# The projection's bias: from a matmul on TensorE to additions into x on GpSimd

### Which function is being tuned?

```python
def reference(x, ctx, bias, wq, wk, wv, proj_w, proj_b, w_fc, b_fc, w_proj, b_proj):
    # x (4, 2048, 512), ctx (4, 77, 512), bias (4, 16, 2048, 77), 16 heads of 32
    n = layernorm(x)
    q, k, v = (n @ wq.T) * 32 ** -0.5, ctx @ wk.T, ctx @ wv.T        # split into heads
    attn = softmax(q @ k.T + bias)                                   # per head
    x = x + (attn @ v) @ proj_w.T + proj_b                           # the bias of the change
    n = layernorm(x)
    h = gelu(quant(n) @ quant(w_fc).T + b_fc)                        # hidden 2048
    return x + quant(h) @ quant(w_proj).T + b_proj
# quant: blocks of 32 share an exponent, 3 bits of mantissa
```

### What was edited?

GpSimd adds the projection's bias to the tiles of x, two tiles in each pass of its own loop over attention tiles 0 to 3, ahead of what else that pass holds. The bias comes as a tile of 128 equal rows, by one load from memory. An addition waits for the first layer norm of its tile, which reads x without the bias; `residual` waits for the addition. The matmul with `pick` goes from the projection, and the terms of this bias go from the split and from `b_rows`.

```diff
...
-    B_FC, B_PROJ, B_OUT, BS = 0, F // D, F // D + 1, F // D + 2
+    B_FC, B_OUT, BS = 0, F // D, F // D + 1
...
-        pick = sb("pick", [P, 2, P], BF16)
+        pick = sb("pick", [P, P], BF16)
         b_rows = sb("b_rows", [P, 2, D], BF16)
+        proj_b_rows = sb("proj_b_rows", [P, D], F32)
...
+        PROJ_B_AT = {0: (0, 1), 1: (2, 3), 2: (4, 5), 3: (6, 7)}
...
-                slots = [(k, 0, B_FC + k) for k in range(F // D)] + [(0, 1, B_PROJ), (1, 1, B_OUT)]
+                slots = [(k, 0, B_FC + k) for k in range(F // D)] + [(0, 1, B_OUT)]
...
-            load_b(proj_b, B_PROJ, 1)
             load_b(b_proj, B_OUT, 1)
             load_chunk(0, 0)
             load_chunk(0, 1)
             load_bias(1)
+            sp.dma_start(proj_b_rows[:], proj_b.rearrange("(r n) -> r n", r=1).to_broadcast([P, D])).then_inc(proj_b_loaded, 16)
...
-            for side in range(2):
-                nc.gpsimd.memset(pick[side * HD:side * HD + 3, side, :], 1.0).then_inc(ones_ready, 1)
-            pool.wait_ge(ones_ready, 3)
+            nc.gpsimd.memset(pick[0:3, :], 1.0).then_inc(ones_ready, 1)
+            pool.wait_ge(ones_ready, 2)
...
             quantize_weights(1)
+            def add_proj_b(t):
+
+                pool.wait_ge(proj_b_loaded, 16)
+                pool.wait_ge(xn_ready, t + 1)
+                nc.gpsimd.tensor_tensor(x_all[:, t, :], x_all[:, t, :], proj_b_rows[:], ALU.add).then_inc(x_biased, 1)
+
             for t in range(TILES):
+                for i in PROJ_B_AT.get(t, ()):
+                    add_proj_b(i)
                 if t >= 3 and t % 2:
                     rstd2((t - 3) // 2)
...
             def residual(t):
                 dve.wait_ge(pj_done, t + 1)
+                dve.wait_ge(x_biased, t + 1)
                 nc.vector.tensor_tensor(x_all[:, t, :], bank[PJ_BANK], x_all[:, t, :], ALU.add).then_inc(x2_ready, 1)
...
             def project_upper(t):
                 pe.wait_ge(o_hi_ready, t + 1)
                 at_least(pe, x2_ready, t)
-                nc.tensor.matmul(bank[PJ_BANK], pick[:, 0, :], b_rows[:, 1, :], start=True, stop=False)
                 for g in range(G):
-                    nc.tensor.matmul(bank[PJ_BANK], o_hi[:, g, :], wp_hi[:, g, :], start=False, stop=False)
+                    nc.tensor.matmul(bank[PJ_BANK], o_hi[:, g, :], wp_hi[:, g, :], start=g == 0, stop=False)
                     nc.tensor.matmul(bank[PJ_BANK], o_hi[:, g, :], wp_lo[:, g, :], start=False, stop=False)
...
```

More of the change, by code:

```diff
@@ L202, in xattn_ffn @@
         x2_ready = sem("x2_ready")
+        proj_b_loaded, x_biased = sem("proj_b_loaded"), sem("x_biased")
         wchunk_loaded = [[sem(f"wchunk_loaded{i}_{hf}") for hf in range(2)] for i in range(2)]
@@ L397, in split_b @@
             def split_b():
-                pool.wait_ge(b_loaded, 3 * 16)
+                pool.wait_ge(b_loaded, 2 * 16)
                 nc.gpsimd.tensor_copy(b_terms[:, 0, :], b_raw).then_inc(b_hi_ready, 1)
@@ L1012, in second_product @@
                     at_least(pe, y_ready, t if t < TILES - 2 else TILES - 2 if t == TILES - 1 else 0)
-                    nc.tensor.matmul(bank[D_BANKS[t]], pick[:, 1, :], b_rows[:, 1, :], start=True, stop=False)
+                    nc.tensor.matmul(bank[D_BANKS[t]], pick[:], b_rows[:, 1, :], start=True, stop=False)
                 if t < TILES - 1:
@@ L1119, in _ @@
                     pe.wait_ge(wp_lo_ready, 1)
-                    pe.wait_ge(b_rows_ready, 6 * 16)
-                    pe.wait_ge(ones_ready, 3)
+                    pe.wait_ge(b_rows_ready, 5 * 16)
+                    pe.wait_ge(ones_ready, 2)
                     project_upper(t - 1)
@@ L1157, in build_program @@
     (terms,), (hidden_terms,) = shapes[7][1], shapes[9][1]
-    b_scratch = nc.dram_tensor("b_scratch", (3, hidden_terms + 2 * terms), BF16, kind="Internal").ap()
+    b_scratch = nc.dram_tensor("b_scratch", (3, hidden_terms + terms), BF16, kind="Internal").ap()
     xattn_ffn(nc, *args, out, b_scratch)
```

### Where does the old version spend its time?

One profiled execution on the slowest core, in us unless ns is written; L12 is line 12 of the kernel. 1 busy time (PEld: TensorE's weight loads), 2 busy tenths in 40 slices (PEclk: granted clock), 3 DMA queues, 4 the chain that ended last, 5 costly groups with the idle time before them and its releaser, 6 DMA issues.

```text
span 204.1 us, 4043 instructions; the slowest of 8 cores (200.9 to 204.1 us)
## 1 busy us (share of the span) xinstructions
PE 183.2 (90%) x1084; PEld 129.8 (64%) x1096; DVE 152.6 (75%) x270; ACT 97.7 (48%) x245; POOL 135.3 (66%) x135
## 2 busy tenths in 40 slices
PE   5499999969978999998979799999959999999993
PEld 5399858958767788787768685855424444444451
DVE  1677978699466559997998956698888889877831
ACT  2025415577346347567757678532805254153130
POOL 6450516860999995699979998550877967847440
PEclk9859999995899999999999999999999999999998
DMA  5999999139106999999993223022053262483521
GB/s 137 250 310 338 314 277 310 36 103 269 64 7 198 267 274 247 170 298 257 173 251 86 55 51 53 3 51 51 2 104 69 37 154 51 103 118 92 154 88 67
DMA packets 42375, 30.30 MB, mean 148 GB/s; under 512 B 33535, under 2 KB 34675, under 8 KB 42355
## 3 DMA queue, kind: packets, MB, share of 16 engines
q1 hardware_dynamic: 42163, 29.98, 59.4%
q0 software_dynamic: 192, 0.08, 0.2%
HBM read 19.91 MB, written 2.12 MB: 108 GB/s over the span
## 4 chain that ended last, share of the span: by engine, by line
PE 64%; DVE 17%; issue 13%; ACT 2%; DMA 2%; DVEq 1%; POOL 0%; SPq 0%; ACTq 0%; POOLq 0%
PE psum L1019 12%; PE psum L994 10%; PE psum L949 5%; PE psum L906 4%; PE psum L909 4%; PE psum L913 4%; PE psum L1028 3%; PE psum L938 3%; DVE psum L707 3%; DVE prob L663 2%; PE psum L896 2%; PE psum L966 2%; DMA x_all<-x 2%; PE psum L972 2%; PE psum L967 2%
## 5 line engine op out<-in xcount | busy, mean ns | idle before, releaser
L500 ACT ACTIVATE prob<-prob,nmx 128x77 f32<-128x77 f32 x128 | 34.0, 349 | 4.3 <-DVE nmx L672 4.3
L391 POOL TENSOR_TENSOR hid<-hid,hmag 128x1024 f32<-128x1024 f32 x16 | 30.6, 1915 | 6.1 <-DVE hmag L718 6.1
L467 POOL TENSOR_TENSOR hq<-hid,hmag 128x512 bf16<-128x512 f32 x24 | 24.7, 1048 | 12.8 <-DVE hid L773 12.5
L530 ACT ACTIVATE psum<-psum 128x512 f32<-128x512 f32 x32 | 18.6, 584 | 28.8 <-PE psum L994 28.7
L394 POOL TENSOR_TENSOR hq<-hid,hmag 128x1024 bf16<-128x1024 f32 x16 | 30.7, 1917 | 2.3
L994 PE MATMUL psum<-wfc_t,xn 128*128 128x512 bf16 x128 | 30.3, 380 | 0.0
L1019 PE MATMUL psum<-wpj_t,prob 128*128 128x512 bf16 x125 | 28.9, 379 | 0.3
L949 PE MATMUL psum<-pairs 124*128 124x66 f32 (+1 forms) x160 | 21.4, 279 | 2.1 <-DVE hmag L718 1.0
L949 PEld LDWEIGHTS psum<-pairs 124*128 124x128 f32 x160 | 20.2, 199 | 3.1 <-issue 2.9
L1019 PEld LDWEIGHTS psum<-wpj_t,prob 128*128 128x128 bf16 x128 | 12.5, 98 | 14.8
L994 PEld LDWEIGHTS psum<-wfc_t,xn 128*128 128x128 bf16 x128 | 11.5, 98 | 13.6 <-issue 2.3
(11 more groups left out here) (116 smaller groups left out, 355.7 us busy)
## 6 DMA issues: line engine op xcount, KB each, us to landing
bias_in<-bias SPq DMA_DIRECT2D x8, 616.0 KB, 6.5
hid<-w_fc SPq DMA_DIRECT2D x8, 512.0 KB, 8.4
hid<-w_proj SPq DMA_DIRECT2D x8, 512.0 KB, 5.4
x_all<-x SPq DMA_DIRECT2D x8, 256.0 KB, 7.8
out<-x_all SPq DMA_DIRECT2D x8, 256.0 KB, 2.3
wfc_t<-wk SPq DMA_DIRECT2D x1, 1024.0 KB, 9.4
wpj_t<-wq SPq DMA_DIRECT2D x2, 512.0 KB, 11.4
wfc_t<-wv SPq DMA_DIRECT2D x1, 1024.0 KB, 12.2
```

The costliest lines, as they stand in the source:

```text
L391: nc.gpsimd.tensor_tensor(w, w, magic, ALU.add).then_inc(wchunk_sum, 1)
L467: nc.gpsimd.tensor_tensor(by_block(hq[:, t % 2, part], XB), by_block(hid_slot[t % 3][:, part], XB), spread(hmag[:, t % 2, k * XB:(k + 1) * ...
L500: last = nc.scalar.activation(part, part, ACT.Exp, bias=nmx[:, t % 2, h:h + 1])
L530: nc.scalar.activation(u_bank(t, k), u_bank(t, k), ACT.Gelu).then_inc(gelu_ready, 1)
```

### How fast was the old version?

| | |
|---|---|
| time, median of 3 runs | 204.67 us (204.66 to 205.4) |
| the profiled execution's own time, and its span on the slowest core | 205.88 us, 204.1 us |
| span of the 8 cores | 200.9 to 204.1 us |
| busy: TensorE (PE) | 183.2 us, 90% |
| busy: VectorE (DVE) | 152.6 us, 75% |
| busy: GpSimd (POOL) | 135.3 us, 66% |
| busy: ScalarE (ACT) | 97.7 us, 48% |

### Did it help?

Slower: a run takes 4.3% more time than it did.

| | before | after |
|---|---|---|
| median of 4 runs | 205.03 us (204.66 to 206.17) | 214.30 us (212.50 to 214.82) |
| ratio, with its 95% interval | | 1.0427 (1.0349 to 1.0504) |
| profiled execution, and span on its slowest core | 205.88 us, 204.1 us | 213.93 us, 212.1 us |
| spans of the 8 cores, and their mean | 200.9 to 204.1 us, 202.54 us | 208.8 to 212.1 us, 210.11 us |
| granted clock of the 8 cores | 0.964 to 0.992 | 0.941 to 0.976 |

A forecast was written before the change was run, and what follows sets the result against it. The prediction took GpSimd to set the pace where the change acts, through its layer-norm scales at the end of tile 3. It summed 204.67 + 4.7 (later scales) - 0.6 (removed matmuls) = 208.8 us, range 206.8 to 210.8.

The forecast's parts named there:

- The cause: End of attention tile 3: eight additions ahead of GpSimd's layer-norm scales delay ScalarE, o_hi, o_lo and the next tile; 4.7 us.
- The price of one addition: GpSimd, ahead of the layer-norm scales: each 128x512 f32 addition takes 1.05 us, the eight about 8.3 us.
- The pause that absorbs: GpSimd's wait for VectorE's constants ahead of 83.12 us: its 3.56 us take up part of the additions, leaving 4.7 us.
- The clock: TensorE behind the late scales: a longer gap could also cost clock; no size given.
- The removed matmuls: TensorE: eight 512-column matmuls go, 0.23 us each; perhaps two behind tile 3 count, some 0.6 us; at most 1.8 us.

### Why the direction was right and the size wrong

The prediction was slower, by 4.1 us (208.8 us, range 206.8 to 210.8); measured were 214.30 us, 9.3 us over the kernel before. The cause it named is the one that the runs show. What failed is the sum. It added eight additions at 1.05 us (written as 8.3 us; 8 x 1.05 is 8.4), took off a pause of GpSimd of 3.56 us and 0.6 us for the removed matmuls, and gave TensorE's clock no term. The additions took 10.06 us, the pause was 2.72 us by the mean of the cores, and the lower clock cost 1.4 us by the mean and 2.8 us on the slowest core.

**The cause: shown.** It said that eight additions ahead of the layer-norm scales in GpSimd's order make the scales late, and that ScalarE, which waits for the scales before it copies out the attention output (o_hi), passes the delay to VectorE and the next tile. On the slowest core ScalarE's wait grew from 2.12 to 8.90 us. With the additions left out the kernel took 205.64 us, 0.9953 of the kernel before; with the same additions moved into places where GpSimd waits anyway it took 205.06 us, 0.9957 of it. So the loss comes from where the additions stand, not from the additions, the new load or the missing matmuls.

**The price of one addition: too small.** It was taken as 1.05 us from a rounding instruction of the same shape. That instruction's second operand is 16 values spread over the columns; the addition reads two full operands, and the eight took 10.06 us, not 8.3. With the second operand spread, a pair took 2.06 us in place of 2.54 (the kernel 213.14 us). The kernel before held a better row, with two full operands:

```profile
51.37 4.60 POOL L448 TENSOR_TENSOR wp_lo<-wpj_t,wp_hi 128x2048 fp32r<-128x2048 f32 x1 [6.91 <-ACT wp_hi L589]
```

A quarter of it is 1.15 us for 512 columns, already over the 1.05 us that was used. The Trainium skill, GPSIMD Engine Reference, section 3.1 (Elementwise — side-by-side cycle accounting), gives 4497 ns for an addition of 2,048 f32 and says that its two inputs take turns on the read port. The subtraction of that size here, at 4.60 us, agrees with the time.

**The pause that absorbs: read from one core.** The sum took 3.56 us off, the pause of GpSimd on the slowest core. Over all eight cores the pause was 1.46 to 3.59 us, mean 2.72. After the change every core takes 47.4 us from the remainder of the projection's weights (wp_lo, the row above) to ScalarE's normalization, where before it was 38.98 to 41.13: the scales come 47.38 - 40.26 = 7.1 us later by the mean, not 4.7. That is close to what the measured sizes give, 10.06 - 2.72 = 7.3 us. By the core that was read alone it is 47.39 - 41.10 = 6.3 us. A core that had been ahead lost more, so the lead of the faster cores did not help. That the scales were done at 96.5 us on the slowest core, near the 97.1 us forecast, is luck: the slowest core before was the one with the latest scales, and the slowest after was not. GpSimd also had a longer wait, the 6.91 us in that row, but it lies ahead of the additions in GpSimd's order and could absorb none of them; five of the eight, put ahead of it, filled it but for 0.65 us on the slowest core.

**The clock: named and not priced.** The prediction said that a longer gap on TensorE could also cost clock, and put no number on it. On core 4, the slowest, TensorE stood 7.47 us, its granted clock fell from 1.00 to 0.50 (from 2.4 to 1.2 GHz) while it stood, and a matmul of the next tile took 0.43 us instead of 0.23. From one tile's o_lo, the remainder that VectorE takes of the attention output, to the next it was 12.85 us there and 11.43 us by the mean, instead of 10.04: 2.8 us on the slowest core, 1.4 us by the mean. The clock fell on all eight cores. On the three where it was back within 5 us the tile took 10.08 to 10.09 us, so the loss is in the clock that stays down. With 24 matmuls put into the gap (the kernel 213.27 us), four cores never lost the clock, a fifth had it back before the gap ended, and all five took 10.08 to 10.09 us; on the other three it fell behind the gap, and they took 11.60 to 11.62 us. The Trainium skill, TensorE: Matmul & The Clock Gate, section "Loop structure matters more than you think", says that with a long wait between matmuls TensorE goes cold, at 4/8 of its clock. The 0.50 in the gap here agrees.

**The removed matmuls: not told apart.** 0.6 us were counted, 1.8 us were the most possible. With the additions left out, the missing matmuls, the shorter start and the new load together won 1.0 us; what the matmuls win beside the late scales was not measured.

**What the sizes add up to.** In the two profiled executions the mean span of the eight cores grew by 7.6 us: 7.0 us are there when the normalization starts, 1.4 us come in the next tile, and 0.8 us are given back behind it. The time of these two executions grew by 8.05 us, the median by 9.3 us, with single executions of one kernel 1.5 to 2.3 us apart. Against the prediction's 4.1 us, 7.1 - 4.7 = 2.4 us more are the scales and 1.4 to 2.8 us the clock. The rest is open. Three cores also show a lower clock for a few microseconds near 155 to 165 us after the change, and six near 150 to 155 us before it; whether that moves the time was not tried.

### What carries over to other kernels?

Work moved to an engine that has time to spare by its busy share (66% here) is priced by what that engine's order puts behind it: the same eight additions cost about 9 us ahead of a result that another engine waits for, and nothing measurable in the engine's own waits. Take the pause that is to absorb it from all cores, and the price from an instruction with the same kinds of operands. When the sum opens a gap on TensorE, add a term for the clock, read from a tile at either level.

### What was not expected of the hardware?

- On GpSimd an addition of 128x512 f32 with two full operands takes 2.48 to 2.55 us for two in a row, and 2.05 to 2.06 us if the second is 16 values spread over 512 columns.
- TensorE's clock can fall behind a gap as well as in it. With 24 matmuls in the gap (5.35 us at full clock) three cores held 1.00 through the gap and fell to 0.50 when TensorE was at work again. The idle time behind these matmuls does not tell which cores fall: 1.44, 2.67 and 1.79 us on the three that did, 0.65 to 2.35 us on the four that never did.
- A fall need not cost time. Where the clock was at 0.50 in the gap and for up to 5 us behind o_lo of the tile before, the tile took 10.08 to 10.09 us, as where the clock never fell; where it was not back until 8 us or more behind it, 11.60 to 12.85 us.
